# Cross-attention: first maxima behind the second piece of keys, and the first shift rows issued ahead of a wait

## The diff under test

The first pieces ahead of the maxima become two instead of three. Behind them come four maxima, the third piece, four maxima, the fourth piece, where four maxima and the fourth piece came before. The items behind these keep their pattern (two maxima ahead of each of the next eight, four ahead of each of the others), so that 68 items of maxima stand ahead of the first tile instead of 64. Twelve warming transposes of TensorE move from behind the third piece to behind the second; four that stood behind the second go. In SyncE's list the four DMAs of the first shift rows come ahead of the wait for the store of the values.

```diff
-FIRST_KEYS = KPIECES - 1
+FIRST_KEYS = 2
-WARM_BEHIND = {("pq", 0, HALVES - 1): 12, ("fk", 0, 0): 4, ("fk", 0, 1): 4, ("fk", 0, 2): 12}
+WARM_BEHIND = {("pq", 0, HALVES - 1): 12, ("fk", 0, 0): 4, ("fk", 0, 1): 12}
...
-        self.take_maxima(QTILES)
-        self.add([("fk", 0, FIRST_KEYS)])
+        for j in range(FIRST_KEYS, KPIECES):
+            self.take_maxima(QTILES)
+            self.add([("fk", 0, j)])
...
             store_v(0)
+            place_shift(0)
             sp.wait_ge(v_written, 16)
             load_v(0, 0)
-            place_shift(0)
...
             take_first(plan.at["fk", 0, 1])
             ctx_high(3)
-            take_first(plan.at["fk", 0, 2])
```

## The computation

```python
q_ = (q @ Wq + bq).reshape(b, lq, N_HEAD, qh)
k_ = (k @ Wk + bk).reshape(b, lv, N_HEAD, qh)
v_ = (v @ Wv + bv).reshape(b, lv, N_HEAD, vh)
scores = jnp.einsum('bqhd,bkhd->bhqk', q_, k_) / np.sqrt(qh).astype(jnp.float32)
attn = jax.nn.softmax(scores, axis=-1)
out = jnp.einsum('bhqk,bkhd->bqhd', attn, v_).reshape(b, lq, V_DIM)
out = out @ Wo + bo
x = q + out
# layer norm of x over its last axis, with ln_g and ln_b
```

## Where the time went without the edit

| what | value |
|---|---|
| median of 3 runs | 1287.74 us (1287.55 to 1293.14) |
| the profiled execution | 1286.38 us, span 1284.6 us |
| TensorE (PE) busy | 1253.4 us, 98% |
| VectorE (DVE) busy | 1087.4 us, 85% |
| ScalarE (ACT) busy | 982.5 us, 76% |
| GpSimd (POOL) busy | 418.0 us, 33% |
| stretch 140 to 300 us | PE 158.84, DVE 139.79, ACT 126.66 of 160 us |
| stretch 1220 to 1230 us | PE 9.57, DVE 9.98, ACT 8.33 of 10 us |
| stretch 1235 to 1245 us | PE 9.19, DVE 0.00, ACT 10.00 of 10 us |

### One profiled run, no edit

How to read it: one execution, slowest core, us unless ns; L and a number is a source line. 1 busy time by engine, 2 the same in 40 slices (tenths; PEclk the granted TensorE clock), 3 DMA queues, 4 the chain that set the end, 5 groups by cost and what they waited for, 6 DMA issues and landing times.

```text
span 1284.6 us, 22857 instructions
## 1 busy us (share of the span) xinstructions
PE 1253.4 (98%) x8636; PEld 598.3 (47%) x8636; DVE 1087.4 (85%) x1972; ACT 982.5 (76%) x1894; POOL 418.0 (33%) x351
## 2 busy tenths in 40 slices
PE   8999999999999999999999999999999999999987
PEld 7644544444444454444544454444544445444323
DVE  6799789898889878998789978889788987899942
ACT  5367788777887778877787777877788777887885
POOL 5652205442072510816026340543307251021301
PEclk9999999999999999999999999999999999999999
DMA  6667273825645264732739237373463617362100
GB/s 182 199 157 175 56 159 96 150 101 101 153 93 126 86 131 123 142 87 86 144 106 185 86 78 159 95 150 102 96 158 79 124 34 136 118 133 37 35 1 17
DMA packets 49334, 143.67 MB, mean 112 GB/s; under 512 B 13604, under 2 KB 16164, under 8 KB 49220
## 3 DMA queue, kind: packets, MB, share of 16 engines
q1 hardware_dynamic: 34248, 101.94, 35.4%
q0 software_dynamic: 14832, 40.27, 12.5%
q10 hardware_dynamic: 144, 0.00, 0.0%
HBM read 87.84 MB, written 53.35 MB: 110 GB/s over the span
## 4 chain that ended last, share of the span: by engine, by line
PE 88%; DVE 6%; ACT 4%; issue 2%; POOL 0%; DVEq 0%; POOLq 0%; ACTq 0%
PE psum L1198 29%; PE psum L1164 27%; PE psum L1070 9%; PE psum L1125 7%; PE psum L1102 6%; DVE mx L919 5%; PE psum L1077 2%; PE psum L1145 2%; PE psum L1091 2%; ACT probs L808 2%; ACT probs L817 2%; PE psum L1132 1%; PE psum L1207 1%; PE psum L1115 1%; PE psum L1082 1%
## 5 line engine op out<-in xcount | busy, mean ns | idle before, releaser
L919 DVE TENSOR_REDUCE mx<-psum 128x1 f32<-128x512 f32 x1536 | 970.3, 683 | 123.6 <-PE psum L1070 123.2
L808 ACT ACTIVATE probs<-psum 128x512 f32<-128x512 f32 (+1 forms) x1592 | 838.0, 600 | 192.0 <-PE psum L1164 190.1
L1164 PE MATMUL psum<-qrys,keys 50*128 50x512 f32 (+1 forms) x1592 | 548.7, 437 | 6.6 <-ACT probs L808 5.8
L1070 PE MATMUL psum<-keys,qrys 48*128 48x512 f32 x1536 | 528.2, 437 | 5.1 <-DVE negT L952 1.5
L1164 PEld LDWEIGHTS psum<-qrys,keys 50*128 50x128 f32 (+1 forms) x1592 | 253.2, 181 | 413.8 <-ACT probs L808 377.3
L1198 PE MATMUL psum<-probs,vals 128*17 128x512 f32 (+1 forms) x3328 | 437.9, 598 | 3.5 <-ACT probs L817 1.0
L1070 PEld LDWEIGHTS psum<-keys,qrys 48*128 48x128 f32 x1536 | 241.9, 185 | 24.2 <-DVE mx L919 8.0
L586 POOL TENSOR_TENSOR high<-whole,zero 128x1604 fp32r<-128x1604 f32 (+1 forms) x21 | 53.2, 2535 | 480.4 <-ACT whole L758 450.7
L1198 PEld LDWEIGHTS psum<-probs,vals 128*17 128x17 f32 (+1 forms) x3328 | 55.1, 95 | 135.8 <-issue 107.2
L615 POOL TENSOR_TENSOR rstd<-mv,eps 128x1 f32<-128x1 f32 x32 | 6.5, 203 | 286.6 <-DVE mv L970 215.5
L1102 PE MATMUL psum<-ctxT,wparts 128*128 128x402 f32 (+1 forms) x384 | 87.5, 363 | 3.9 <-DVE negT L952 3.7
(11 more groups left out here) (104 smaller groups left out, 633.6 us busy)
## 6 DMA issues: line engine op xcount, KB each, us to landing
keys<-kparts SPq DMA_DIRECT2D x62, 401.0 KB, 9.1
vunits<-v_stage SPq DMA_DIRECT2D x8, 1768.0 KB, 6.0
vals<-vunits SPq DMA_DIRECT2D x32, 442.0 KB, 4.9
keys<-kparts SPq DMA_DIRECT2D x62, 200.5 KB, 8.0
kparts<-high POOLq DMA_DIRECT2D x15, 802.0 KB, 8.2
kparts<-whole POOLq DMA_DIRECT2D x15, 802.0 KB, 10.2
ctx_in<-in_ctxT SPq DMA_DIRECT2D x7, 1604.0 KB, 6.7
qrys<-qparts SPq DMA_DIRECT2D x62, 128.0 KB, 9.1
```

The lines of the kernel that those rows point to most:

```text
L808: act.activation(probs[0:rows, s % PBUFS, h * BANK:(h + 1) * BANK], s_bank[n % SBANKS][0:rows, :], ACT.Exp, scale=SCALE).then_inc(probs_re ...
L919: dve.tensor_reduce(mx[u % 2][:, i, p, t, c:c + 1], bank, AX.X, ALU.max).then_inc(dve_took, 1)
L1070: mm = pe.matmul(bank, qrys[g][rows, p, t * P:(t + 1) * P], keys[g][rows, p, c * BANK:(c + 1) * BANK], start=True, stop=True)
L1164: pe.matmul(s_bank[n % SBANKS][0:w, :], keys[g][rows, p, kt * P:kt * P + w], qrys[g][rows, p, :], start=True, stop=True).then_inc(scores_r ...
```

## Timing with the edit

Change in run time: +1.6%.

The changed kernel takes 1309.18 us (median of 4 runs, 1307.78 to 1310.89) against 1287.78 us of the kernel before: 21.4 us more, a ratio of 1.0157 with a 95% interval of 1.0127 to 1.0186. The profiled execution took 1309.81 us, with a span of 1308.0 us against 1284.6.

What follows compares the result with a forecast made beforehand. No engine was taken as full in the opening, and VectorE as setting the pace at the end. 1.4 us lost, 2.0 saved and up to 1 for the third unit's keys gave 1287.5 us, no change, range 1285.0 to 1290.3.

Steps and rivals of the forecast that it cites:

- The first maxima can begin 2.4 us earlier, and the third piece's keys pay for it: Opening: the first maxima need only the second piece of keys, so begin some 2.4 us earlier; the third piece waits for them.
- So the tiles begin about 1.4 us later: End of the opening: with four more maxima done there, the tiles begin about 1.4 us later.
- The walk through the ring of banks: Opening, four PSUM banks passed between engines: third piece's matmuls near 19.7 us, second block of the key projection near 28.5.
- TensorE does the same work in the middle in another order: Middle of the kernel: TensorE's work stays the same and only its order changes; no time was counted for it.
- Four maxima fewer at the end are worth 2.0 us: End, where VectorE sets the pace: four fewer maxima save up to 2.48 us, taken as 2.0 because of ScalarE's exponentials.
- The third unit's keys by DMA cost up to 1 us: Third unit: maxima standing four further ahead of the loads of its keys cost up to 1 us.
- the strongest way to slower: TensorE waits some 2 us for the third unit's keys, less later; the end gives back only 1 us: about 1291 us.
- The moved line gains nothing by itself: First shift rows in SyncE's list: the move avoids a wait for the values' store but gains nothing, the projections coming first.
- the forecast's 0.3 us: First shift rows in the kernel before: issued at 67.67 us, about 0.3 us behind VectorE's last step on them.
- The sum: Whole kernel: 1.4 us later at the start, 2.0 saved at the end, up to 1 for the third unit's keys: 1287.5 us.

## Afterwards

### Why the prediction was wrong

The prediction was no change, 1287.5 us with 1285.0 to 1290.3; the time is 1309.2. The main cause is that 68 items of maxima stand ahead of the first tile where 64 stood. With those four items alone added to the kernel before, its opening untouched, it took 1302.2 us, 13.6 more; with the new opening and 64 items it took 1294.0 us, 5.4 more. (An item is one block of scores, whose row maxima VectorE takes.) In the changed kernel these maxima reach keys that aren't there yet: TensorE waited 3.74 us for low parts that GpSimd makes and 2.98 us for the loads of the third unit, and behind each wait it ran for nine us at half clock. The costs don't simply add: with 68 items, the last four directly ahead of the first tile, the new opening and the old one took the same (1301.8 and 1302.2 us). And of the 13.6 us of the four items alone only 5.2 us of waits are seen in the trace (3.7 us for the shift, 1.5 us for loads); where the rest lies stays open.

Step by step:

- *The first maxima can begin 2.4 us earlier, and the third piece's keys pay for it.* Right. TensorE began the maxima at 17.87 us instead of 20.77, of which 0.55 us are an earlier start of the whole (the second piece's low part ended at 17.72 us instead of 18.27). Walked through the four banks, the second block of the key projection was to begin near 28.5 us, and began at 28.20 (27.11 before).
- *So the tiles begin about 1.4 us later.* This is the step that failed: they began 9.14 us later (81.51 against 72.37). The walk through the ring of banks ended at 28.5 us and what came behind was shifted as a block. But the maxima of the second pair of heads need keys whose low parts GpSimd makes in eight steps of about 1.04 us. Before, the last of these ended at 44.17 us, 0.14 us ahead of the first of these maxima; in the changed kernel it ended at 46.82 us, and the maxima stood four items further ahead. TensorE waited 3.74 us there, to 46.97 us, and then ran for nine us at half clock. With four of the items moved from ahead of these keys to directly ahead of the first tile the kernel took 1301.8 us, 7.4 less. Without the four, and with the opening's gaps filled so that the clock stayed up, the tiles began 1.8 us later. That is near the 1.4 us of the forecast, in part by luck: a wait of 2.0 us for GpSimd's keys is in it, which the forecast didn't have.
- *TensorE does the same work in the middle in another order.* The order was not free. The shift's turn now stands ahead of other items, and TensorE waits half a us for it 14 times instead of 7, 3.7 us more in all; the kernel before with only the four items added has the same 14 waits.
- *Four maxima fewer at the end are worth 2.0 us.* Right for VectorE, mis-sized for the kernel: from the queries of the last sequence to the first wide tile it took 244.72 us against 244.74. VectorE came to its last negation 2.07 us sooner, but the tiles become wide at the same tile as before, and the narrow tile left without maxima takes the gain: 4.64 us from the last negation to the first wide exponentials, against 2.58.
- *The third unit's keys by DMA cost up to 1 us; in the strongest way to slower TensorE waits there for some 2 us, 1291 us in all.* The mechanism came true and the price was too low. TensorE waited 2.98 us for these loads (the queries landed last), and 1.23 and 0.43 us at the first units of two later sequences; nine us at half clock followed the first. What this costs by itself is not shown: in the profiled run of the kernel before with four items more no wait was left at the third unit, and a half clock from 62 to 92 us had brought the tiles there later. That fall began ahead of the four items (77.95 us), so they didn't cause it.
- *The moved line gains nothing by itself.* Right as far as the runs show. Before, the rows were issued at 67.67 us, 0.03 us behind the end of VectorE's last step on them (the forecast's 0.3 us counts from its start), so nothing held them. With the shift rows back behind the wait the changed kernel took 1311.8 us, with an interval that overlaps the changed kernel's.
- *The clock.* The sum had no term for it. The mean clock was 0.986 to 0.990 in the changed kernel's four runs. Six of 26 runs of the kernel before had a clock in that range too, and took 1293.1 to 1297.4 us, 1295.2 in the mean; the changed kernel's mean is 1309.3. So by this comparison, an estimate, 14 of the 21.4 us remain at the same clock, for waits and order, and about 7 go with the clock.

That the half clock follows a wait is shown for one of them: with the wait of 3.74 us filled by transposes, the clock behind it was 1.00 instead of 0.51. That time can be saved so is not: in the profiled run of that kernel the clock fell later, for 40 us, and the median was 1311.8 us, though one run of four, at a mean clock of 0.995, took 1301.5 us. The Trainium skill says on the page "TensorE: Matmul & The Clock Gate", section "What's actually happening", that the array's clock is set by how busy the engine has been recently. The traces agree behind the two long waits; the 40 us at half clock with TensorE busy for 38.92 don't fit it.

### What to carry to other kernels

Before a stream of work is moved further ahead, list for each of its later elements who makes what it needs and when, not just for the first: here the first element gained 2.9 us and the 27th (of the second pair) and the 105th (of the third unit) hit keys that were in time before, for the 27th by 0.14 us. Work that runs in order on the engine that sets the pace turns a producer that is just in time into a stall of that engine, and such a stall can be paid again in clock. And a gain at the far end counts only if what comes behind it starts earlier too.

### What the runs showed of the hardware

- The granted clock of TensorE fell to the lower level without a long wait: in the new opening with 64 items it was 0.50 from 22 to 31 us, and the engine's waits there were 0.95 us at most. With transposes in those gaps it was 1.00.
- It can stay there while the engine works: 40 us at 0.50 with TensorE busy for 38.92 of them, and in the kernel before with four items more, 30 us at 0.50 with 28.97 busy, a stretch that began ahead of these four. Which event ends or starts such a stretch stays open.
- The same kernel differs by it from run to run: the kernel before took 1286.0 to 1287.8 us at a mean clock of 0.999, and 1296.5 to 1297.4 at 0.986 to 0.988. A difference of a few us between two kernels is best read beside their clocks.
